# Row maxima from high parts alone, and a new order of the engines in an attention block

**Profile.** The page is one execution under the profiler, slowest core; times in us unless marked ns, Lnnn a source line. Parts: engine busy times, 40 slices in busy tenths (PEclk is TensorE's granted clock), DMA queues, the critical chain, the costliest instruction groups (busy, mean ns, idle before and its releaser), DMA issues.

```text
span 555.7 us, 7724 instructions
## 1 busy us (share of the span) xinstructions
PE 517.3 (93%) x2324; PEld 393.3 (71%) x2324; DVE 404.3 (73%) x1158; ACT 417.2 (75%) x729; POOL 131.9 (24%) x160
## 2 busy tenths in 40 slices
PE   4688998998998888999999999999999999999993
PEld 3356666666665556888888888888888888888782
DVE  4676687687686957687877877967967977876744
ACT  3467677767764469798898897897887887988862
POOL 5224443542543301011211211211201202102021
PEclk9899999999999999999999999999999999999997
DMA  6730000000000000000000000000000000000001
GB/s 171 246 109 1 1 1 0 1 2 0 1 1 1 1 2 2 0 1 19 19 0 19 19 0 19 19 0 19 3 16 19 0 19 19 0 19 19 0 20 38
DMA packets 19096, 11.75 MB, mean 21 GB/s; under 512 B 897, under 2 KB 17666, under 8 KB 19074
## 3 DMA queue, kind: packets, MB, share of 16 engines
q1 hardware_dynamic: 19074, 11.48, 6.9%
HBM read 7.28 MB, written 4.19 MB: 21 GB/s over the span
## 4 chain that ended last, share of the span: by engine, by line
PE 82%; DVE 8%; POOL 4%; ACT 3%; issue 2%; POOLq 0%; DVEq 0%; ACTq 0%
PE ps_h L1173 42%; PE ps_yt L1004 9%; PE ps_g L1173 5%; PE ps_y L1173 5%; PE ps_u L1173 5%; PE ps_prep L1017 3%; PE ps_prep L950 2%; PE ps_s L988 2%; PE ps_s L986 2%; PE ps_max L966 2%; POOL w_lo L362 2%; DVE row_max L684 1%; PE ps_max L972 1%; DVE max_junk L680 1%; PE ps_y L1223 1%
## 5 line engine op out<-in xcount | busy, mean ns | idle before, releaser
L1173 PE MATMUL ps_h<-h_hi,w_hi 128*128 128x512 f32 x512 | 204.7, 400 | 1.7 <-ACT h_full L542 1.1
L1173 PE MATMUL ps_h<-h_lo,w_hi 128*128 128x512 f32 x512 | 202.3, 395 | 0.0
L1173 PEld LDWEIGHTS ps_h<-h_hi,w_hi 128*128 128x128 f32 x512 | 96.2, 188 | 25.8 <-DVE h_lo L789 1.7
L1173 PEld LDWEIGHTS ps_h<-h_lo,w_hi 128*128 128x128 f32 x512 | 96.4, 188 | 22.0
L356 POOL TENSOR_TENSOR ln_rstd<-ln_var,minus_half 128x8 f32<-128x8 f32 (+1 forms) x19 | 27.9, 1466 | 245.3 <-DVE ln_var L250 245.3
L783 DVE SCALAR_TENSOR_TENSOR h_full<-ps_u,scales,gate 128x512 f32<-128x512 f32 x64 | 47.7, 748 | 48.9 <-ACT gate L531 48.9
L1004 PE MATMUL ps_yt<-probs,xa 128*128 128x512 f32 (+1 forms) x192 | 77.2, 502 | 3.2 <-POOL probs L345 3.2
L542 ACT ACTIVATE h_full<-ps_h,scales 128x512 f32<-128x512 f32 x64 | 44.0, 688 | 31.1 <-PE ps_h L1173 22.7
L435 ACT ACTIVATE probs<-ps_s 128x512 f32<-128x512 f32 (+1 forms) x96 | 45.2, 493 | 23.2 <-PE ps_s L988 22.5
L794 DVE TENSOR_TENSOR h_lo<-h_full,h_hi 128x512 fp32r<-128x512 f32 x64 | 44.0, 701 | 17.8 <-ACT h_hi L547 17.8
L799 DVE TENSOR_TENSOR h_lo<-h_full,h_hi 128x512 fp32r<-128x512 f32 x64 | 43.7, 685 | 16.9 <-ACT h_hi L558 16.9
(11 more groups left out here) (111 smaller groups left out, 926.1 us busy)
## 6 DMA issues: line engine op xcount, KB each, us to landing
out_dram<-x_sb SPq DMA_DIRECT2D x16, 256.0 KB, 2.3
x_sb<-x_dram SPq DMA_DIRECT2D x7, 512.0 KB, 3.7
w_raw<-w_mlp_t_dram SPq DMA_DIRECT2D x1, 2816.0 KB, 12.1
x_sb<-x_dram SPq DMA_DIRECT2D x2, 256.0 KB, 3.0
w_basis<-w_basis_dup_t_dram SPq DMA_DIRECT2D x1, 64.0 KB, 2.9
w_v_sb<-w_v_dram SPq DMA_DIRECT2D x1, 64.0 KB
w_o_sb<-w_o_t_dram SPq DMA_DIRECT2D x1, 64.0 KB
w_vx<-b_v_dram SPq DMA_DIRECT2D x1, 0.5 KB
```

Of the source, the lines that this page charges most:

```text
L1173: ins = pe.matmul(bank, w[:, chunk, cols], h[:, k, :], start=(k == 0 and n == 0), stop=(k == len(weights) - 1 and n == len(passes) - 1))
```

**Old kernel.**

| what | value |
|---|---|
| time, median of 3 runs | 559.1 us (558.27 to 560.36) |
| profiled execution: time, span | 557.5 us, 555.7 us |
| TensorE busy | 517.3 us, 93% of the span |
| VectorE, ScalarE, GpSimd busy | 73%, 75%, 24% |
| granted TensorE clock, mean of the span | 0.987 of full |
| TensorE busy from 60 to 80 us and from 80 to 100 us | 19.14 and 18.59 of 20 us |
| start of one attention step to the next (73.30 to 95.00 to 116.15 us) | 21.7 and 21.2 us |
| TensorE busy from 220 to 500 us, the MLP | all of it |

**Reference program.**

```
xn = layernorm(x)                                  # B, T, C = 8, 1024, 128
latent = xn @ W_basis.T                            # R = 64
v = xn @ W_v.T + b_v
scores = latent @ latent.T / sqrt(R)               # causal
y = softmax(scores) @ v ;  out = y @ W_o.T + b_o
x = x + layernorm(out)
h = silu(lin(ln(x), w1)) * lin(ln(x), w2)          # 128 -> 512
h = gelu(lin(h, h1)); h = gelu(lin(h, h2))         # 512 -> 512
x = x + layernorm(lin(h, w3))                      # 512 -> 128
```

**Change tried.** The chunks of scores from which the row maxima are taken are now `lat_hh` times `lat_hh`. Both halves of the 128 partitions hold the high part, so that they come out as twice the product of the high parts. The constant row of `lat_l1` is -0.5 where it was 1.0, and the maximum is copied as it is where it was negated. `max_scores` thus waits for the rounded high part alone, and `scores` waits for the other parts. A step opens with the latents of batch b+1, and the first two projections in it (those of batch b-1) go to the two banks of `ps_max`, not of `ps_prep`. The lists of TensorE, VectorE, ScalarE and GpSimd are reordered in the step: among other things `lay_max` comes last on TensorE, the layernorm statistics of a later batch come after the maxima on VectorE, and the weights' low parts come after the last causal mask on GpSimd. The first batch has a new order as well. The shapes, types and the number of the matmuls stay as they are. Six short hunks that only pass a bank to `project` or `copy_o` in another form are left out of the diff.

```diff
                                        base=BANK - P, pattern=[[-1, BANK]], channel_multiplier=1))
-            st.then(pool.memset(lat_l1[0][R:R + 1, :].bitcast(F32), 1.0))
-            pool.memset(lat_l1[1][R:R + 1, :].bitcast(F32), 1.0).then_inc(consts_ready, 1)
-            pool.wait_ge(consts_ready, 1)
             def rstd1(b, h=1, cols=slice(None)):
...
             rstd1(0, 1, y_cols)
+            pool.wait_ge(ln1_rstd, 2)
+            st.then(pool.memset(lat_l1[0][R:R + 1, :].bitcast(F32), -0.5))
+            pool.memset(lat_l1[1][R:R + 1, :].bitcast(F32), -0.5).then_inc(consts_ready, 1)
+            pool.wait_ge(consts_ready, 1)
             def copy_hm(b, h):
...
             copy_hm(0, 0)
+            rstd1(1)
             copy_hm(0, 1)
-            rstd1(1)
             for j in range(GT):
...
                     causal(b, 1)
-                if b + 2 < B:
+                    causal(b, 2)
+                    causal(b, 3)
+                if 0 < b < B - 2:
                     rstd1(b + 2)
...
                     rstd_both(0)
-                if b > 0:
-                    causal(b, 2)
-                    causal(b, 3)
                 if b + 1 < B:
...
                     rstd_post(b - 1)
+                if b == 0:
+                    rstd1(2)
                 causal(b, 4)
-                for k in w_at[b]:
-                    lo_weights(k)
                 causal(b, 5)
...
                 causal(b, 7)
+                for k in w_at[b]:
+                    lo_weights(k)
             def add_y(g):
...
         def _(act):
-            def normalise(b, tiles, h=1):
+            def normalise(b, tiles, h=1, last=True):
...
                                          ACT.Identity, bias=ln_bias[:, t:t + 1], scale=ln_rstd[:, t:t + 1])
-                ins.then_inc(xn_ready, 1)
+                if last:
+                    ins.then_inc(xn_ready, 1)
             def copy_xt(b, h):
...
-            def copy_o(b, i, bank):
+            def copy_o(b, i, from_bank):
                 act.wait_ge(o_done, NG * b + i + 1)
...
                 act.copy(o_sb[b % 2][:, OT * i:OT * (i + 1), :],
-                         ps_prep[:, bank, 0:OT * (C + 1)].rearrange("p (t c) -> p t c", c=C + 1)).then_inc(o_ready, 1)
+                         from_bank[:, 0:OT * (C + 1)].rearrange("p (t c) -> p t c", c=C + 1)).then_inc(o_ready, 1)
             def copy_max_row(b, h, bank):
                 act.wait_ge(max_row_done, HALVES * b + h + 1)
-                act.mul(lat_hm[b % 2][R:R + 1, h * BANK:(h + 1) * BANK], bank[0:1, h, :],
-                        -1.0).then_inc(max_row_ready, 1)
+                act.copy(lat_hm[b % 2][R:R + 1, h * BANK:(h + 1) * BANK],
+                         bank[0:1, h, :]).then_inc(max_row_ready, 1)
             def hi_weights(k):
...
             normalise(0, range(0, 2), 0)
-            normalise(0, range(4, 6), 1)
+            normalise(0, range(4, 5), 1)
             copy_xt(0, 0)
+            copy_xt(0, 1)
             round_lat(0, 0)
-            copy_xt(0, 1)
             round_lat(0, 1)
...
             exp(0, 1)
-            normalise(1, half_tiles[0])
+            normalise(1, range(0, 2), last=False)
             exp(0, 2)
             exp(0, 3)
+            normalise(1, range(2, 4))
             normalise(1, half_tiles[1])
...
                 n = b + 1
+                if n < B:
+                    round_lat(n, 0)
                 if b > 0:
...
                     exp(b, 1)
-                    copy_o(b - 1, 2, 0)
-                    copy_o(b - 1, 3, 1)
+                if n < B:
+                    round_lat(n, 1)
+                if b > 0:
+                    copy_o(b - 1, 2, ps_max[:, 0, :] if n < B else ps_prep[:, 0, :])
+                    copy_o(b - 1, 3, ps_max[:, 1, :] if n < B else ps_prep[:, 1, :])
                     exp(b, 2)
                     exp(b, 3)
-                if n < B:
-                    round_lat(n, 0)
                 exp(b, 4)
-                if n < B:
-                    round_lat(n, 1)
+                for k in w_at[b]:
+                    hi_weights(k)
+                copy_yt(b, 0)
                 exp(b, 5)
-                copy_yt(b, 0)
-                if b == B - 1:
+                if 0 < b < B - 2:
+                    normalise(b + 2, range(0, 4))
+                if n == B:
                     round_xt(0)
                 exp(b, 6)
+                if 0 < b < B - 2:
+                    normalise(b + 2, range(4, 6), last=False)
+                if n < B:
+                    copy_o(b, 0, ps_prep[:, 0, :])
+                if b == 0:
+                    normalise(2, range(0, 4))
+                exp(b, 7)
+                if b == 0:
+                    normalise(2, range(4, 6), last=False)
+                if n < B:
+                    copy_o(b, 1, ps_prep[:, 1, :])
                 if b + 2 < B:
-                    normalise(b + 2, half_tiles[0])
-                if n < B:
-                    copy_o(b, 0, 0)
-                    copy_o(b, 1, 1)
-                exp(b, 7)
-                for k in w_at[b]:
-                    hi_weights(k)
+                    normalise(b + 2, range(6, 8))
                 exp(b, 8)
-                if b + 2 < B:
-                    normalise(b + 2, half_tiles[1])
                 exp(b, 9)
                 if n == B:
-                    copy_o(b, 0, 1)
+                    copy_o(b, 0, ps_prep[:, 1, :])
                 exp(b, 10)
                 exp(b, 11)
-                if n == B:
-                    copy_o(b, 1, 1)
                 if b + 2 < B:
                     copy_xt(b + 2, 0)
+                if n == B:
+                    copy_o(b, 1, ps_prep[:, 1, :])
+                if n < B:
+                    copy_yt(b, 1)
+                if b + 2 < B:
+                    copy_xt(b + 2, 1)
                 if n < B:
...
                     copy_max_row(n, 1, ps_max)
-                if b + 2 < B:
-                    copy_xt(b + 2, 1)
-                if n < B:
-                    copy_yt(b, 1)
             def silu(g, c):
...
             def prep_step(b):
                 n = b + 1
-                if b + 2 < B:
-                    ln1_stats(b + 2, 0)
-                    ln1_variance(b + 2, ln1_stats(b + 2, 1))
-                else:
+                lo_lat(n, 0)
+                if b > 0:
+                    last = post_stats(b - 1, range(2, NG))
+                lo_lat(n, 1)
+                take_max(n, 0, 1)
+                if b == 0:
+                    ln1_variance(2, ln1_stats(2, 1))
+                elif b + 2 < B:
+                    ln1_scale(b + 2)
+                if b > 0:
+                    post_variance(b - 1, last)
+                take_max(n, 2, 3, 4)
+                if b == 0:
+                    ln1_scale(2)
+                take_max(n, 5, 6, 7, 8, 9, 10, 11)
+                join_max(n)
+                post_stats(b, range(0, 2))
+                if b > 0:
+                    add_x1(b - 1)
+                if b + 3 < B:
+                    ln1_stats(b + 3, 0)
+                    ln1_variance(b + 3, ln1_stats(b + 3, 1))
+                elif b + 3 == B:
...
                     both_variance(0, x1_stats(1, at=GT))
-                if b > 0:
-                    last = post_stats(b - 1, range(2, NG))
-                lo_lat(n, 0)
-                if b > 0:
-                    post_variance(b - 1, last)
-                if b + 2 < B:
-                    ln1_scale(b + 2)
-                lo_lat(n, 1)
-                take_max(n, 0, 1, 2, 3, 4, 5, 6, 7)
-                post_stats(b, range(0, 1))
-                take_max(n, 8, 9)
-                post_stats(b, range(1, 2))
-                take_max(n, 10, 11)
-                join_max(n)
-                if b > 0:
-                    add_x1(b - 1)
             def x1_stats(g, at=0):
...
             normalise_first(0, range(2, 4))
+            ln1_scale(0, 1, y_cols)
+            normalise_first(1, range(5, 8))
             fold_values()
-            ln1_scale(0, 1, y_cols)
-            normalise_first(1, range(6, 8))
-            lo_lat(0, 0)
-            take_max(0, 0, 1, 2, 3)
-            lo_lat(0, 1)
-            take_max(0, 4)
             ln1_stats(1, 0)
             ln1_variance(1, ln1_stats(1, 1))
-            take_max(0, 5, 6, 7)
-            centre_output()
+            take_max(0, 0, 1, 2, 3)
+            lo_lat(0, 0)
             ln1_scale(1)
+            take_max(0, 4, 5, 6, 7)
+            lo_lat(0, 1)
             take_max(0, 8, 9, 10, 11)
             join_max(0)
+            centre_output()
+            ln1_stats(2, 0)
             for b in range(B - 1):
...
             def latents(b, h):
                 pe.wait_ge(xt_ready, HALVES * b + h + 1)
-                if b >= 2:
-                    pe.wait_ge(o_ready, NG * (b - 2) + 3 + h)
                 pe.matmul(ps_prep[:, h, :], w_basis_x[:], xt[:, h * BANK:(h + 1) * BANK],
...
                     if n == 0 or n == max_first:
```

(110 more changed lines are left out.)

**Forecast.** The prediction took TensorE as nearly full in the steps, the start as a chain of waits across engines, and the MLP as TensorE-bound. 4 us (steps) + 8 us (start) = 12 us off 559.1 gave 547 us, range 541 to 555.

**Effect.** The edit saved 1.2% of the run time.

The changed kernel takes 552.6 us (median of 4 runs, 552.1 to 552.9) where the kernel before took 559.7 us beside it (558.3 to 560.5): a ratio of 0.9875, 95% interval 0.985 to 0.990. In the later measurements the kernel before took about 557 to 559 us in most executions and 559.6 to 560.1 us in 5 of 35, whose mean granted clock was 0.993 to 0.996; how the four executions here divide is not on record.

What follows compares the result with a forecast made beforehand.

Steps and rivals of the forecast that it cites:

- this move among three: Start: batch 1's statistics no longer hold up batch 0's maxima; ScalarE's 4.05 us wait for batch 1's normalisation goes.
- The reason that it put first: Start, batch 0: the first maxima no longer wait for the remainders of the latents; no size of its own.
- The third reason: Start: GpSimd's first power, now behind two memsets, starts 0.8 us earlier.
- Term 1, the start: Batch 0's stretch and the step behind it shorten by 8 us in all; first scores near 16 us, not 18.59.
- Term 2, the steps: Six attention steps: 0.9 to 1.4 us off each, about 7 us, less 3 us for new waits: 4 us.
- Both old waits: TensorE in the steps: 0.92 us for joined maxima and, in some steps, 0.49 us for a causal mask; both should close.
- 3 us for new waits: Taken off the steps' gain because ScalarE's list is denser at the opening of a step and around its middle.
- Term 3, the end of attention: Behind the steps: no term of its own; the prediction says only that the MLP is bound by TensorE and untouched.
- The worst case named: ScalarE holds up attends by over 2 us in each of seven steps, start gains 5 us: 564 us; slower: 0.04.

**Why the prediction was right on the direction, and too large in size.**

The forecast was 547 us within 541 to 555, with 8 us from the start and 4 us from the steps; measured were 552.6 us. The change is faster, and the gain is 7 us in the first measurement and 4 us in the second, where 12 were forecast.

**The main cause of the gain is one move in the first batch:** VectorE takes batch 1's layernorm statistics ahead of batch 0's maxima, not in their middle. With this move alone undone the kernel took 556.7 us against 557.4 us for the kernel before (ratio 0.9988, 0.997 to 1.000), so that nearly all of the gain was gone. The last maxima were then laid at 30.1 us, not 23.5, and the first scores of batch 1 came at 50.9 us, where the kernel before had 51.1 and the changed one 45.1. The move costs VectorE next to nothing, since the 2.4 us of statistics and variance fall into a time in which it had waited for the first latents (2.88 us before):

```profile
12.05 0.69 DVE L669 TENSOR_TENSOR lat_hl<-ps_prep,lat_hh 64x512 fp32r<-64x512 f32 x1 [2.88 <-ACT lat_hh L428]
```

In the middle of the maxima those 2.4 us are only the first link. ScalarE waits 3.90 us for them and for GpSimd's 1.64 us power behind them, TensorE runs out of work, and a stretch of 4 us at a granted clock of 0.50 follows (the lower of the two levels, 1.2 GHz). From 22 to 26 us the mean clock was 0.50 to 0.59 in the three traces with the old place of the statistics, and at 1.00 in all seven with the new one. The prediction named this move among three, and that part held. What is shown is that the new start needs the move: its rest without it gains 0.2 us at that mark. Whether the move alone, in the kernel before and with its old arithmetic, would bring the gain was not run.

**The reason that it put first was no reason by itself.** It said that the maxima need not wait for the low parts of the latents any more. With this alone the kernel took 558.3 us, ratio 1.0007 (0.999 to 1.002): VectorE made the low parts ahead of the maxima anyway, so its own list held them up and no semaphore did. The arithmetic allows VectorE to take four maxima before it makes a low part; the moved statistics stand ahead of both and do not need it. The third reason, GpSimd's first power 0.8 us earlier, came true (5.66 us, not 6.46), but the first matmul of the latents came 0.7 us later (10.98 us, not 10.30).

**Term 1, the start: 8 us forecast, 6 to 7 us found.** The forecast put the first scores near 16 us (16.63 measured). The stretch to the laid maxima gave the 8 us by itself (31.36 to 23.50 us). The step behind it, for which a gain was forecast too, lost 1.9 us. About 1 us of that is work of the next step (the latents of batch 2, which now come first), and the rest a true loss: the stretch at the lower clock was not removed but moved there (granted clock 0.66 from 28 to 33 us), behind a wait of 1.71 us for VectorE's maximum that had been 1.10 us. The clock is not all of the loss: with the new start alone, in an execution whose clock stayed at 1.00, this stretch took 20.8 us, in one whose clock fell 22.4 us, and in the kernel before 19.7 us. So the step that was sized wrong is that batch 0's stretch and the step behind it shorten by 8 us in all.

**Term 2, the steps: 4 us forecast, next to none found.** The mark on the first scores gives 1.4 us, but about 1 us of it is the latents of batch 2 that moved out of the stretch, and five whole steps with the same work took 107.1 us where they took 106.8. Both old waits did close, the 0.92 us for the joined maxima and the 0.49 us for a mask, 7.2 us in the six steps and so as forecast. The forecast took off 3 us for new waits, and it sought them on ScalarE. They came from VectorE, and were 7.9 us in the six steps: in that of batch 2 TensorE waits 0.91 and 0.45 us for the maxima of chunks 2 and 4. VectorE had become later at that point for two reasons.

The first is the order: the statistics of a later batch, the low parts of both halves and the statistics of the attention output all stand ahead of the first maximum. With the maxima moved up in this list the kernel took 550.1 us against 553.9, and a step 20.95 us against 21.4. (One 128x8 operation of the variance became short again with it, 0.16 us where its mean had been 0.59, so that this run does not part the two reasons fully.)

The second is that VectorE's instructions became longer. From 60 to 160 us it is busy for 85.0 us where it was 74.8, for nearly the same work. The eight adds of the attention output take 2.44 or 3.46 us where they took 2.18, beside GpSimd's subtraction of the weights; and a 128x8 operation takes 0.88 us where it took 0.16, beside GpSimd's copy of the high parts. With the subtraction back in its old place in all steps the adds took 2.17 us again, but the kernel was not faster for it (555.7 us, ratio 0.997, where the change has 0.992): six steps took 3.0 us more, with waits of 0.95 us for a mask and 1.39 us for a maximum. So it is shown that VectorE's list in its new order costs time in the steps, and not that the longer adds do. That the copy is the cause for the small operation is read from the traces and was not tried by itself.

The Trainium skill, in "SBUF — State Buffer", section "Who interferes with whom", says that a VectorE instruction with two inputs in SBUF contends with a GpSimd instruction that reads SBUF; the adds and the small operations have two such inputs, so the traces agree, with 343 to 450 ns as the mean of an add. VectorE's maxima, with one input in SBUF, did not grow (483 and 486 ns), nor did the remainder of the latents, with one input in PSUM, which took its 0.68 us beside that same copy.

**Term 3, the end of attention, was not in the sum: 2.5 us lost.** The forecast took everything behind the steps as untouched. But the last adds now run beside the last subtraction (3.51 us, not 2.19), the check of the low weights stands behind them on VectorE, TensorE waits 2.37 us for it, not 1.24, and the granted clock falls to 0.50 behind this wait, as in all four traces that have it. With the last subtraction alone put back, the wait was 1.24 us, the clock stayed at 1.00, and the eight matmuls of four attends took 3.38 us, not 4.60. Against this, the step ahead of it took 0.9 us more; the total, 552.5 us against 553.9, is no clear difference by its interval. In one of the six traces with the short wait the clock fell too, so the longer wait makes the fall likely, and is not its only condition.

**Sum.** 7.9 - 1.9 + 1.4 - 2.5 = 4.9 us between the two profiled executions. Each is a single one, and two executions of the kernel with the new start alone were 3.3 us apart, so that terms of 1 to 2 us are not sharp. The 1.9 and the 1.4 both hold the 1 us of work that changed sides. Beside the new start the new steps bring nothing in all: on one chip the whole change took 553.9 us, and the kernel with the new start and the old steps 553.6 us. The medians of the first measurement differ by more (7.2 us); the kernel before was 2 us slower there (559.7 us) than in the two later ones (557.4 and 557.6), and why is open. How near the forecast of the time came is in part luck: of the 12 us there were 7.2 us in the first measurement, and 3.7 in the later one. The worst case named, 2 us more in each of seven steps with a gain of 5 at the start, adds up to 568 us and not to the 564 stated; it did not come.

**What to carry to other kernels.**

Look in the exposed start of a pipeline for work of the next item in the middle of the chain of this one: 2.4 us of VectorE's time there had cost 6 us, since other engines and the clock hung on it, and VectorE had been idle as long a little earlier. When a wait is taken away, ask whether the engine behind it was free at all; here its own list held the result back, and the dropped wait alone gave nothing. When the lists of VectorE and GpSimd are reordered, lay their two-input and SBUF-reading operations side by side on the time axis: nearly the same instructions took 10 us more in 100, on an engine that then ended the next wait. And before a difference of 1 or 2 us between two traces is given to a cause, look whether the clock fell in the same places in both.

**What the runs showed of the hardware.**

A VectorE operation on 128x8 elements, 0.16 us alone, took 0.88 us when it came while a 1.03 us GpSimd copy was under way; it ended with that copy (95.87 and 95.85 us), as if it had waited for it. GpSimd's subtraction kept its 1.27 to 1.28 us beside VectorE's adds, which grew from 2.18 to 2.44 us beside one and to 3.46 us beside two. At the end of attention the granted clock fell to 0.50 behind a wait of 2.36 to 2.38 us in four traces out of four. Behind a wait of 1.22 to 1.25 us it stayed at 1.00 in five traces and fell in one (0.55 from 191 to 194 us), with the same list on TensorE as in the kernel before, where it stayed. In the changed kernel the fall went with 4.60 us for the eight matmuls behind it, not 3.38. Nor does the clock fall alike in two executions of one kernel: with the new start alone it was 1.00 in one and 0.57 in the other from 32 to 36 us, with TensorE busy all of that time in both and for 1.19 of the 4 us before it in both.
